# DeepFM forward pass, batch 512: four gathers as single-row DMAs, with ScalarE's share of them laid between its stages

### What does this kernel compute?

```python
emb = emb_tables[f_idx, x_sparse]            # 512 x 26 x 32
lin = lin_tables[f_idx, x_sparse]
linear_logit = lin.sum(axis=1)
s = emb.sum(axis=1)
fm_logit = 0.5 * ((s * s).sum(axis=-1) - (emb * emb).sum(axis=(1, 2)))
h = concatenate([emb.reshape(512, 26 * 32), x_dense], axis=1)
h = relu(h @ W0 + b0)                        # 845 -> 1024
h = relu(h @ W1 + b1)                        # -> 512
h = relu(h @ W2 + b2)                        # -> 256
return sigmoid(linear_logit + fm_logit + (h @ Wout + bout)[:, 0])
```

### What does the change do?

- `BY_ROW` becomes quad 4 of blocks 9, 11, 13 and 15: 102 gathers become 100, and 256 single rows become 512. SyncE issues 312 of them and ScalarE 200: 64 after the weights, 64 between group 0 and group 1, and 12 in each of the first six tail blocks (4 behind the squares, 8 behind the sigmoid).
- ScalarE waits for the first slots before it issues its first DMA. SyncE loads the single slots before the rest of the slots, and VectorE works out the single rows' addresses before the second part of the row numbers.
- The pair gather of blocks 10/11, 12/13 and 14/15 is issued, and its transposes done, one block earlier. TensorE does layer 0's first slice of the next block before layer 1 of this one. For that, layer 0 of the tail gets two pairs of banks in turn, and layers 1 and 2 one bank each.

```diff
@@ -20,8 +20,10 @@
 QUARTERS = P // BLOCK
-BY_ROW = ((0, 14), (0, 15))
-ACT_ROWS = 32
+BY_ROW = ((4, 9), (4, 11), (4, 13), (4, 15))
+ACT_EARLY = 64
+ACT_BETWEEN = 64
+ACT_PER_BLOCK = 12
 LOADED = 16
@@ -37,14 +39,14 @@
-def tail_pair_column(pair):
-    first = sum(len(g) // 2 * (2 * QUADS + 1) for g in GROUPS)
-    return first + (pair - TAILS[0] // 2) * (2 * QUADS + 1)
-def tail_column(quad, block):
-    return tail_pair_column(block // 2) + 1 + block % 2 * QUADS + quad
+def tail_order():
+    order = [(TAIL_SLICE, TAILS[0] // 2)]
+    for b in TAILS:
+        if b % 2 == 1 and b != TAILS[-1]:
+            order.append((TAIL_SLICE, b // 2 + 1))
+        order += [(q, b) for q in range(QUADS) if (q, b) not in BY_ROW]
+    return order
@@ -63,7 +65,9 @@
     ROW_BYTES = 4 * ROW
+    ACT_TAIL = ACT_PER_BLOCK * (len(TAILS) - 2)
     FIRST = pair_column(1, GROUPS[1][0] // 2)
+    GROUPED = pair_column(0, 0) + sum(len(g) // 2 * (2 * QUADS + 1) for g in GROUPS)
     M1, M2, M3 = H1 // P, H2 // P, H3 // P
@@ -193,9 +197,9 @@
-        tail_l0 = [ps1[:, half, 0, 0:P] for half in range(2)]
-        tail_l1 = [ps1[:, 2 + n, 0, 0:H2 // QUARTERS] for n in range(2)]
-        tail_l2 = [ps2[:, n, 0, 0:H3 // QUARTERS] for n in range(2)]
+        tail_l0 = [[ps1[:, 2 * n + half, 0, 0:P] for half in range(2)] for n in range(2)]
+        tail_l1 = ps2[:, 0, 0, 0:H2 // QUARTERS]
+        tail_l2 = ps2[:, 1, 0, 0:H3 // QUARTERS]
         tail_s = ps3[0:BLOCK, 0, 0:D]
@@ -210,9 +214,9 @@
             queue.wait_ge(first_bytes_ready, 1)
-            for first in range(singles[0], singles[-1] + 1, LOADED):
+            for first in range(singles.start, singles.stop, LOADED):
                 _, at = nc.values_load_multi_w_load_instructions(
-                    first_byte[0:1, first:first + LOADED], engines=[engine], min_val=0,
+                    first_byte[0:1, first:min(first + LOADED, singles.stop)], engines=[engine], min_val=0,
                     max_val=(rows - 1) * ROW_BYTES,
@@ -224,10 +228,13 @@
         def _(sp):
-            for n, some in enumerate((slice(0, FIRST), slice(FIRST, GATHERS))):
-                sp.dma_start(slot[:, :, some], slots[:, :, some]).then_inc(slot_loaded[n], 16)
+            sp.dma_start(slot[:, :, 0:FIRST], slots[:, :, 0:FIRST]).then_inc(slot_loaded[0], 16)
             sp.dma_start(single_slot[:], single_slots).then_inc(single_slot_loaded, 16)
-            fetch_rows(sp, mybir.EngineType.SP, range(ACT_ROWS, SINGLES))
+            sp.dma_start(slot[:, :, FIRST:GATHERS], slots[:, :, FIRST:GATHERS]).then_inc(slot_loaded[1], 16)
+            fetch_rows(sp, mybir.EngineType.SP, range(P))
+            fetch_rows(sp, mybir.EngineType.SP, range(P + ACT_EARLY, 2 * P))
+            fetch_rows(sp, mybir.EngineType.SP, range(2 * P + ACT_BETWEEN, 3 * P))
+            fetch_rows(sp, mybir.EngineType.SP, range(3 * P + ACT_TAIL, SINGLES))
@@ -254,13 +261,11 @@
                         gather(gathered[g][q], quad_rows[:, q, b, :], quad_column(g, q, b))
-            for n, b in enumerate(TAILS):
-                if n % 2 == 0:
-                    gather(tail_pairs[n // 2], pair_rows[:, b // 2, :], tail_pair_column(b // 2))
-                for q in range(QUADS):
-                    if (q, b) in BY_ROW:
-                        continue
-                    gather(tail_gathered[n][q], quad_rows[:, q, b, :], tail_column(q, b))
+            for at, (k, b) in enumerate(tail_order(), GROUPED):
+                if k == TAIL_SLICE:
+                    gather(tail_pairs[b - TAILS[0] // 2], pair_rows[:, b, :], at)
+                else:
+                    gather(tail_gathered[b - TAILS[0]][k], quad_rows[:, k, b, :], at)
@@ -327,7 +332,6 @@
             row_ids(0, slice(0, FIRST))
-            row_ids(1, slice(FIRST, GATHERS))
             raw, row0, byte0 = (single_slot[:, n, :] for n in range(3))
@@ -338,6 +342,7 @@
                                            ).then_inc(first_bytes_ready, 1)
+            row_ids(1, slice(FIRST, GATHERS))
             nc.vector.memset(bias_row[:], 0.0).then_inc(zeroed, 1)
@@ -401,8 +406,8 @@
                 if more:
-                    if (n + 1) % 2 == 0:
-                        turn_pair(n + 1)
+                    if n % 2 == 0 and n + 2 < len(TAILS):
+                        turn_pair(n + 2)
                     turn_tail(n + 1, [0])
@@ -413,7 +418,7 @@
                 dve.wait_ge(tail_l2_done, n + 1)
-                nc.vector.scalar_tensor_tensor(r3[:, n, :], tail_l2[n % 2], 0.0, out_weight[:], ALU.max, ALU.mult,
+                nc.vector.scalar_tensor_tensor(r3[:, n, :], tail_l2, 0.0, out_weight[:], ALU.max, ALU.mult,
                                                accum_out=dnn[:, n:n + 1]).then_inc(dnn_ready, 1)
@@ -507,33 +512,35 @@
                         for j in range(QUARTERS):
-                            mm = nc.tensor.matmul(in_quarter(tail_l0[half], j), x_t[0:rows_, k, tail_cols[n]],
+                            mm = nc.tensor.matmul(in_quarter(tail_l0[n % 2][half], j), x_t[0:rows_, k, tail_cols[n]],
                                                   quarter(w0_sb[0:rows_, k, :], j)[:, some],
...
+            def tail_l1_bias(n):
+                for j in range(QUARTERS):
+                    nc.tensor.matmul(in_quarter(tail_l1, j), first_one[:], quarter(bias_row[:, 0:H2], j),
+                                     start=True, stop=False, skip_group_check=True)
             def tail_l1_all(n):
-                for j in range(QUARTERS):
-                    nc.tensor.matmul(in_quarter(tail_l1[n % 2], j), first_one[:], quarter(bias_row[:, 0:H2], j),
-                                     start=True, stop=False, skip_group_check=True)
                 for c in range(M1):
...
                     for j in range(QUARTERS):
-                        mm = nc.tensor.matmul(in_quarter(tail_l1[n % 2], j), h1_t[:, n, c, :],
+                        mm = nc.tensor.matmul(in_quarter(tail_l1, j), h1_t[:, n, c, :],
                                               quarter(w1_sb[:, c, :], j), start=False, stop=(c == M1 - 1),
...
                 for j in range(QUARTERS):
-                    nc.tensor.matmul(in_quarter(tail_l2[n % 2], j), first_one[:], quarter(bias_row[:, H2:], j),
+                    nc.tensor.matmul(in_quarter(tail_l2, j), first_one[:], quarter(bias_row[:, H2:], j),
                                      start=True, stop=False, skip_group_check=True)
...
                     for j in range(QUARTERS):
-                        mm = nc.tensor.matmul(in_quarter(tail_l2[n % 2], j), h2_t[:, n, c, :],
+                        mm = nc.tensor.matmul(in_quarter(tail_l2, j), h2_t[:, n, c, :],
                                               quarter(w2_sb[:, c, :], j), start=False, stop=(c == M2 - 1),
@@ -563,9 +570,12 @@
                 more = n + 1 < len(TAILS)
+                tail_l1_bias(n)
+                if more:
+                    tail_l0_slices(n + 1, [0])
                 tail_l1_all(n)
                 if more:
-                    tail_l0_slices(n + 1, [0, 1, 2])
+                    tail_l0_slices(n + 1, [1, 2])
                 tail_sum(n)
@@ -608,6 +618,7 @@
+            act.wait_ge(slot_loaded[0], 16)
             act.dma_start(x_t[PAIR:TAIL, TAIL_SLICE, :], dense_t).then_inc(dense_loaded, 16)
@@ -624,30 +635,36 @@
             nc.scalar.activation(warm[:], warm[:], ACT.Sigmoid)
-            fetch_rows(act, mybir.EngineType.Activation, range(ACT_ROWS))
+            fetch_rows(act, mybir.EngineType.Activation, range(P, P + ACT_EARLY))
             act.wait_ge(col_loaded, 16)
-            for g in range(len(GROUPS)):
-                activate_group(g)
+            activate_group(0)
+            fetch_rows(act, mybir.EngineType.Activation, range(2 * P, 2 * P + ACT_BETWEEN))
+            activate_group(1)
...
                     half = slice(part_ * P, (part_ + 1) * P)
-                    nc.scalar.activation(r1[:, n, half], tail_l0[part_], ACT.Relu).then_inc(r1_ready, 1)
+                    nc.scalar.activation(r1[:, n, half], tail_l0[n % 2][part_], ACT.Relu).then_inc(r1_ready, 1)
                 act.wait_ge(tail_x_ready[n], SLICES)
...
                                      accum_out=quad_sq[:, b:b + 1]).then_inc(tail_squares, 1)
+                mine = 3 * P + n * ACT_PER_BLOCK
+                if n < len(TAILS) - 2:
+                    fetch_rows(act, mybir.EngineType.Activation, range(mine, mine + 4))
                 act.wait_ge(tail_l1_done, n + 1)
-                nc.scalar.activation(r2[:, n, :], tail_l1[n % 2], ACT.Relu).then_inc(r2_ready, 1)
+                nc.scalar.activation(r2[:, n, :], tail_l1, ACT.Relu).then_inc(r2_ready, 1)
                 act.wait_ge(zeroed, 3)
...
                                      bias=col[0:1, BOUT:BOUT + 1]).then_inc(tail_probs, 1)
+                if n < len(TAILS) - 2:
+                    fetch_rows(act, mybir.EngineType.Activation, range(mine + 4, mine + ACT_PER_BLOCK))
@@ -673,11 +690,11 @@
```

(10 more changed lines are left out.)

### What did one profiled run look like?

One profiled execution on the slowest core, in us unless ns is written; L12 is line 12 of the kernel. 1 busy time (PEld: TensorE's weight loads), 2 busy tenths in 40 slices (PEclk: granted clock), 3 DMA queues, 4 the chain that ended last, 5 costly groups with the idle time before them and its releaser, 6 DMA issues.

```text
span 141.7 us, 5559 instructions
## 1 busy us (share of the span) xinstructions
PE 108.3 (76%) x2260; PEld 100.2 (71%) x2260; DVE 37.8 (27%) x192; ACT 26.4 (19%) x114; POOL 96.9 (68%) x106
## 2 busy tenths in 40 slices
PE   0003796384399999982879998999999889998982
PEld 0003786284399998981879988989898787877871
DVE  0551000000041400000054203353426243625331
ACT  0000400000009132000044332131323131312221
POOL 0577777777777777787777777777787777777300
PEclk9999999969959999999699999999999999999999
DMA  3999993222111101111101111111111111121100
GB/s 75 281 353 395 360 347 52 17 12 14 15 19 14 18 13 19 15 15 15 14 12 19 17 15 19 17 20 19 19 19 19 17 16 19 19 24 14 14 5 0
DMA packets 7209, 8.45 MB, mean 60 GB/s; under 512 B 3024, under 2 KB 5297, under 8 KB 7183
## 3 DMA queue, kind: packets, MB, share of 16 engines
q10 hardware_dynamic: 2921, 6.23, 13.1%
q0 software_dynamic: 3264, 1.73, 10.8%
q1 hardware_dynamic: 998, 0.14, 1.3%
HBM read 8.09 MB, written 0.00 MB: 57 GB/s over the span
## 4 chain that ended last, share of the span: by engine, by line
POOL 66%; issue 22%; DMA 5%; PE 3%; DVE 1%; POOLq 1%; ACT 1%; DVEq 0%
POOL quad_rows L244 61%; POOL pair_rows L244 5%; DMA quad_rows<-table,row_id 3%; DMA slot<-slots 2%; PE ps L524 1%; POOLq L76 1%; PE ps L510 1%; PE ps L536 0%; DVE h_t L400 0%; DVE h_t L411 0%; ACT r L644 0%; ACT r L636 0%; ACT probs L649 0%; PE ps_row L558 0%; DVE r L416 0%
## 5 line engine op out<-in xcount | busy, mean ns | idle before, releaser
L244 POOL DMA_INDIRECT quad_rows<-table,row_id x94 | 89.0, 947 | 28.7 <-issue 28.7
L424 PE MATMUL ps<-x_t,w_sb 128*128 128x128 f32 (+1 forms) x224 | 37.2, 338 | 26.5 <-DVE x_t L295 13.5
L424 PEld LDWEIGHTS ps<-x_t,w_sb 128*128 128x128 f32 (+1 forms) x224 | 34.9, 247 | 28.6 <-issue 23.4
L510 PE MATMUL ps<-w_sb,x_t 128*32 128x128 f32 (+1 forms) x896 | 30.1, 274 | 1.8 <-DVE x_t L358 1.8
L510 PEld LDWEIGHTS ps<-w_sb,x_t 128*32 128x32 f32 (+1 forms) x896 | 23.8, 110 | 3.5 <-DVE x_t L358 3.1
L424 PE MATMUL ps<-h,w_sb 128*128 128x128 f32 x160 | 18.5, 275 | 0.0
L424 PEld LDWEIGHTS ps<-h,w_sb 128*128 128x128 f32 x160 | 18.2, 192 | 0.0
L524 PE MATMUL ps<-w_sb,h_t 128*32 128x128 f32 x512 | 15.6, 274 | 2.5 <-DVE h_t L400 2.5
L524 PEld LDWEIGHTS ps<-w_sb,h_t 128*32 128x32 f32 x512 | 13.5, 110 | 4.7 <-DVE h_t L400 4.7
L295 DVE STREAM_TRANSPOSE x_t<-quad_rows 128x128 f32<-128x128 f32 x12 | 3.7, 312 | 48.7 <-DMA quad_rows<-table,row_id 48.6
L244 POOL DMA_INDIRECT pair_rows<-table,row_id x8 | 7.7, 964 | 6.7 <-DVE row_id L283 4.5
(11 more groups left out here) (71 smaller groups left out, 67.9 us busy)
## 6 DMA issues: line engine op xcount, KB each, us to landing
w_sb<-w ACTq DMA_DIRECT2D x7, 512.0 KB, 9.1
quad_rows<-table SPq DMA_DIRECT2D x224, 0.1 KB
w_sb<-w ACTq DMA_DIRECT2D x2, 1024.0 KB, 13.0
quad_rows<-table,row_id POOLq DMA_INDIRECT x94, 2.8
quad_rows<-table ACTq DMA_DIRECT2D x32, 0.1 KB
w_sb<-w ACTq DMA_DIRECT2D x1, 312.0 KB
pair_rows<-table,row_id POOLq DMA_INDIRECT x8, 3.7
slot<-slots SPq DMA_DIRECT2D x1, 78.0 KB, 4.3
```

The source lines that it names most:

```text
L244: pool.indirect_dma_start(out=dst, out_offset=None, in_=table, in_offset=bass.IndirectOffsetOnAxis(ap=row_id[:, at:at + 1], axis=0),).then ...
L424: return nc.tensor.matmul(ps_, w[0:rhs.shape[0], k, m * P:m * P + P], rhs, start=start, stop=stop, skip_group_check=True)
L510: mm = nc.tensor.matmul(in_quarter(tail_l0[half], j), x_t[0:rows_, k, tail_cols[n]], quarter(w0_sb[0:rows_, k, :], j)[:, some], start=(i = ...
```

### How fast was the old version?

| what | us |
|---|---|
| median of 3 runs | 143.45 |
| the profiled execution | 143.55 |
| its span in the trace | 141.7 |
| TensorE busy | 108.3 (76%) |
| GpSimd busy | 96.9 (68%) |
| VectorE busy | 37.8 (27%) |
| ScalarE busy | 26.4 (19%) |
| first slots landed / first gather starts | 3.99 / 4.98 |
| first Relu of group 0 | 42.52 |
| last gather starts / ends | 131.57 / 132.51 |

### Did it help?

New time over old: 1.205, so slower.

The kernel takes 173.13 us (median; 171.43 to 175.12) against 143.54 in the same session: a ratio of 1.205, 95% interval 1.200 to 1.209, so 29.6 us slower. The forecast was 159 us in 151 to 164: the right side, but 14 us too low. Ratios and intervals here compare fast runs alone, so a ratio can differ a little from the quotient of two medians.

What follows compares the result with a forecast made beforehand. ScalarE, blocked while issuing rows, was to delay its Relus and so TensorE: 87.1 + 9 + 6 x 8.1 + 6.5 put the last block's first Relu at 151.2, 15.8 us later; 143.45 + 15.8 = 159.3. Predicted 159 us, range 151 to 164.

Steps and rivals of the forecast that it cites:

- a row's price: On ScalarE: issuing 32 single rows took 12.46 us, so 0.39 us a row, with ScalarE blocked while it issues.
- Two gathers fewer: On GpSimd: at 1.25 us a gather, the last ends 2.5 us sooner; 141 us if nothing else came in the way.
- 64 rows ahead of group 0: On ScalarE: rows begin near 20 and end near 45, against a first group-0 Relu at 42.5, so 2.5 us late.
- the forecast's 25: On ScalarE: the time to issue 64 rows, 25 us; the 64 between the groups were to end near 82.
- the forecast 57: End of group 0: its probabilities slip from 54.3 to about 57 us.
- 13.2 us of delay instead of 9: First Relu of group 1: rows between the groups end near 82 against 72.6, so 9 us late, which TensorE can't make good.
- instead of 8.1: Tail: ScalarE reaches the next block after about 8.1 us, past TensorE's 6.56 and the gathers' 7.5.
- 5.2 less 0.4: Tail block, first Relu to sigmoid: 5.2 us before, less 0.4 for the slice moved ahead; eight rows then add 3.1.
- 87.1 + 9 + 6 x 8.1 + 6.5: Last block's first Relu: block 8's at 87.1, 9 late, six blocks of 8.1, 6.5 for the seventh; 151.2 us against 135.36.
- The rest of the change, called off the path: TensorE's shortened wait, the earlier pairs and the earlier row numbers were said to lie off the path that sets the end.

### Why was the prediction right in its mechanism and wrong in its size?

**Main cause.** The rows that ScalarE issues delay its own Relus, TensorE waits for those, and for part of its later work it then runs at the lower clock. Together that made the kernel 29.6 us slower. 64 rows between the groups held up the first Relu of group 1 from 72.58 to 85.82 us; with these rows and none in the tail the kernel took 156.0 us (one run), and with 32 instead of 64, at the same number of row DMAs, 143.6. Eight rows behind each block's sigmoid held up the next block's first Relu; with 12 rows a tail block and none between the groups the kernel took 161.4 us, and with only the four rows behind the squares 142.6 (one run each). With every row on SyncE and two gathers by row instead of four, the rest of the change kept, it took 142.7 us, no different from the kernel before in the same session (143.25).

The Trainium skill, in DMA: Bandwidth & Descriptors, "Issuing engines are not separate DMA queues", says that starting DMAs from several engines saves only the sequencer time of starting them, which is usually small beside the transfer. The trace agrees that this time is what is at stake: starting 64 rows of 132 bytes took ScalarE 27.3 us. No row here shows what their transfers took, so the comparison itself isn't tested.

**The step that failed.** The forecast priced every stretch at TensorE's full clock and left the lower clock out of the sum. Read from the trace, that is 8.5 of the 13.3 us by which block 15's first Relu missed the forecast. The term of a row's price was too small as well, and gave another 4.3 us. Which block ran at which clock was not changed by itself in any run, so the two sizes are readings of one trace.

**Two gathers fewer: right.** A gather cost 1.25 us before and after. The last one ended at 128.88 instead of 132.51 us, 3.6 us sooner where the forecast had 2.5; the first one also started 0.8 us sooner. The forecast that this would be off the path held: the last block's first Relu came 35.6 us after it.

**64 rows ahead of group 0: right in time, by two causes.** The forecast had ScalarE end these rows near 45 and group 0's first Relu 2.5 us late; they ended at 44.78, and the Relu came at 44.98 instead of 42.52. But that Relu waited for TensorE, whose last 16 matmuls of group 0's layer 0 started only at 43.69, because the last of its gathered rows landed late. The transpose of those rows, first with all rows on SyncE, then in the kernel after:

```profile
37.94 0.31 DVE L298 STREAM_TRANSPOSE x_t<-quad_rows 128x128 f32<-128x128 f32 x1 [4.61 <-DMA quad_rows<-table,row_id]
43.23 0.31 DVE L300 STREAM_TRANSPOSE x_t<-quad_rows 128x128 f32<-128x128 f32 x1 [4.66 <-DMA quad_rows<-table,row_id]
```

GpSimd started that gather at 35.49 and 35.51 us, so the 5.3 us lie in the landing. The forecast had no such term. It didn't change the outcome: with the same 64 rows ahead of group 0 and four a tail block, the transpose stood at 43.26 and the kernel took 142.6 us.

**Price of a row: a term mis-sized.** The forecast took 12.46 us for 32 rows, 0.39 us each. It is 0.43: between the end of group 0's sigmoid at 58.54 and the Relu at 85.82 lie 27.3 us for 64 rows. What was missed is the load of addresses into registers, one for 16 rows, which stands ahead of the DMAs. It shows when the kernel before is asked for that line on ScalarE:

```profile
L214 ACTq TENSOR_LOAD <-first_byte x2: 1239/1272/1306, 15.7 to 22.4; - x2
```

Two loads of 1.27 us; the first, at 15.7, ran beside the activation table's load at 15.62, so the 12.46 us hold only one of the two. (12.46 + 1.3) / 32 = 0.43. For group 1's Relu the 64 rows took 2.3 us more than the forecast's 25. Group 0's end, at 58.5 instead of the forecast 57, gave another 1.5, and 0.4 was lost in rounding (57 + 25 is 9.4 us after 72.6, not 9): 13.2 us of delay instead of 9. In the tail, a block with rows at full clock took 8.4 to 8.6 us instead of 8.1. The 4.8 to 5.0 us from its first Relu to its sigmoid were as forecast (5.2 less 0.4); from there to the next block's Relu it was 3.6 us (106.13 to 109.75), where the forecast left 3.3. (Its own terms, 5.2 - 0.4 + 3.1, give 7.9; the 0.2 up to 8.1 is about the sigmoid's 0.28.)

The Trainium skill, in DMA: Bandwidth & Descriptors, "Latency and other measured facts", gives a floor of about 600 ns for a register load of this kind (`tensor_load`). The traces put the shortest on ScalarE after the change, a load of four addresses, at 481 ns, below that; the median of the 20 loads, of four, eight and sixteen addresses, is 724 ns and the longest 1503.

**TensorE's clock: left out of the sum.** It shows in four places.

- End of group 0: the granted clock from 40 to 45 us was 0.50, and the last 16 matmuls of layer 0 took 3.75 us. With the same 64 rows ahead of group 0 and four a tail block they started at the same time, at 0.77 in that stretch, and took 2.02; group 0's sigmoid then started at 56.77 instead of 58.18. So 1.4 of the 1.5 us by which group 0 ended later than forecast are the clock.
- Group 1: TensorE sat idle from 75.6 to 86.25 us, and the granted clock from 80 to 90 us was 0.54. Layer 1 of group 1 then took 8.82 us, where it took 7.31 before; as it also started sooner behind its first Relu, 0.8 us of that are left.
- Three tail blocks: at a granted clock of 0.84 and 0.83 they took 10.0 to 10.4 us instead of 8.4, 5.2 us in all. With rows at full clock TensorE was busy for 6.3 of 8.4 us in block 9, where blocks 8 to 10 before had 6.1 to 6.3 of 6.4 to 6.7.
- The block after the last rows: 0.77, and 7.56 us instead of 6.5.

The two lines below are layer 1 of block 9, at full clock, and of block 10. The granted clock was 0.50 from 120 to 122 us and 1.00 from 124 us:

```profile
110.43 1.95 PE L531 MATMUL ps<-w_sb,h_t 128*32 128x128 f32 x64 [2.25 <-DVE h_t L405]
118.83 2.63 PE L531 MATMUL ps<-w_sb,h_t 128*32 128x128 f32 x64 [2.14 <-DVE h_t L405]
```

With 64 rows between the groups and none in the tail, the clock was 1.00 from 100 us to the end; with tail rows alone 0.83 was back in three blocks.

The Trainium skill, in TensorE: Matmul & The Clock Gate, "What's actually happening", says that the clock is set by how busy TensorE has been and is either 1.2 or 2.4 GHz. The trace agrees on the two levels: within the block whose mean is 0.84 it goes from 0.50 to 1.00.

**The sum, term by term.** Forecast for block 15's first Relu: 87.1 + 9 + 6 x 8.1 + 6.5 = 151.2. Measured: 101.1 + 55.8 (six blocks, 9.3 each) + 7.56 = 164.5. Of the 13.3 us missed, 5.0 lie ahead of block 8 (2.3 row price, 1.5 later end of group 0, 0.4 rounding, 0.8 net of the slow layer 1), 7.2 in the six blocks (5.2 by the clock, the rest by the row price), 1.1 in the seventh (the clock). From that Relu to the end of the span, 6.4 us against 6.3 before, was as forecast.

**The rest of the change, called off the path: right.** TensorE's first slice ahead of layer 1, the pairs a block early and the earlier row numbers made no measurable difference together, nor did the later weights and the shared banks. What each of them does alone was not tried.

### What carries over to other kernels?

An engine's busy share leaves out what its queue does: DMAs issued and addresses loaded. Before work is laid into an engine's idle stretch, take the length of that stretch from the timeline, price the issue with its register loads (here 0.43 us a row, so 32 rows fit into 18 us and 64 don't), and look at what stands next in that engine's order. And when TensorE will be made to wait, price its later work at the lower clock too, not only the wait: here three tail blocks took 10.0 to 10.4 us instead of 8.4.

### What did the runs show of the hardware that was not expected?

A load of 16 addresses into ScalarE's registers took about 1.3 us, a fifth of the 6.8 us that 16 rows cost with it, and was hidden where it ran beside an activation table's load. While ScalarE issued its 64 rows ahead of group 0, gathers that GpSimd had issued on time landed up to 5 us late (the transpose at 43.23 instead of 37.94 us), and by 54.84 us, 10 us after its last row, the delay was gone; what in the transfers causes it was not tried. And tail blocks that carry the same twelve rows ran at different clocks: two at 1.00 (8.6 and 8.4 us), three at 0.84 and 0.83 (10.0 to 10.4 us), and one at 1.00 again (8.36 us). What picks the moment isn't settled by these runs.
